# A tail of 54 blocks built from half-blocks, weights as one table row per expert pair, and weight loads moved to SyncE

## The diff under test

- The queue and the rows count in half-blocks of 256. Within the turns a block is still 512 rows of one class. In the tail a block is two halves, each of a class of its own: at most 419 halves in all, of which 312 are taken in the turns, so that the tail has 54 blocks. Each half has its own row load and weight load, and its own matmuls (256 columns in place of 512) and Gelu instructions (8 a block in place of 4).
- The expert weights are stored to DRAM as 28 tables, one for each class, with both experts and the biases in a row; a block's (a half's, in the tail) weights come with one DMA in place of four.
- The tail's bias addition goes from ScalarE (1 instruction of 512) to VectorE (2 of 256).
- Weight loads and table stores are issued by SyncE, in pieces between its first image loads; the tables are stored by 28 DMAs in place of 2. The first image's copies on ScalarE don't wait for the weights any more; TensorE and VectorE prepare the weights between the pair's first and second image. 13 of the 41 clearing DMAs stay in the first turn, behind the table stores, and 28 go to the second.
- The queue is computed over 4 chunks of 128 slots in place of 2; the number of its steps stays (12).

```diff
-BLOCKS = ALL // BLK + CLASSES
+HALF = BLK // 2
+HALVES_MAX = ALL // HALF + CLASSES - 1
-TAIL = BLOCKS - TAIL0
+TAIL = -(-(HALVES_MAX - 2 * TAIL0) // 2)
-TAIL_RING = 8
+TAIL_RING, TAIL_W = 8, 6
...
+                    if n == 0 and a == (0, 1):
+                        load_weights(1)
+                        load_tok(0)
+                        load_experts()
+                    if n == 0 and a == (1, 1):
+                        fill_first()
+                        store_tables()
+                        clear_first()
...
             def load_tail(k):
                 r = k % TAIL_RING
-                load_rows(TAIL0 + k, t_xb[:, r, :, :], t_w1[:, r, :], t_w2[:, r, :, :], S[f"t_rows{r}"], S[f"t_w{r}"])
+                for v in range(2):
+                    load_rows(2 * (TAIL0 + k) + v, HALF, t_xb[:, r, 2 * v:2 * v + 2, :], t_w[:, k % TAIL_W, v, :],
+                              S[f"t_rows{r}"], S[f"t_w{r}"])
...
                 if k >= 1:
-                    pe.wait_ge(S["t_h_ready"], 4 * (k - 1) + 2 * q + 2)
-                for e in range(2):
-                    h = slice(64 * e, 64 * e + 64)
-                    ins = pe.matmul(psum[:, HB0 + 2 * q + e, :], t_w1[h, k % TAIL_RING, 128 * q:128 * q + 128],
-                                    xts[h, k % 2, :], start=True, stop=True)
+                    pe.wait_ge(S["t_h_ready"], 8 * (k - 1) + 4 * q + 4)
+                for v in range(2):
+                    t = slice(HALF * v, HALF * v + HALF)
+                    for e in range(2):
+                        h = slice(64 * e, 64 * e + 64)
+                        ins = pe.matmul(psum[:, HB0 + 2 * q + e, t], t_w1[h, k % TAIL_W, v, 128 * q:128 * q + 128],
+                                        xts[h, k % 2, t], start=True, stop=True)
...
             def pre(n, name, *a):
-                if name == "gs" and isinstance(n, int) and n == 0:
+                if name == "stats" and a == (1, 0) and n == 0:
                     prepare_weights()
...
             def tail(k):
+                if 1 <= k <= TAIL:
+                    dve.wait_ge(S["t_y_half"], 2 * k)
+                    if k >= 3:
+                        dve.wait_ge(*tail_done("t_o_full", k - 3))
+                    for v in range(2):
+                        t = slice(HALF * v, HALF * v + HALF)
+                        ins = dve.tensor_scalar(y_sb[:, (k - 1) % 2, t], psum[:, T_Y[(k - 1) % 2], t],
+                                                t_w1[:, (k - 1) % TAIL_W, v, HID:HID + 1], None, ALU.add)
+                    ins.then_inc(S["t_y_ready"], 1)
```

More of the change, by code:

```diff
@@ L328, in build_program @@
         opened = sb("opened", [128, 1])
-        q_col = sb("q_col", [128, 2, 4])
-        queue = sb("queue", [33, SLOTS], I32)
-        q_pair, q_base = queue[0:2, :], queue[32:33, :]
+        q_col = sb("q_col", [128, CHUNKS, 2])
+        queue = sb("queue", [2, SLOTS], I32)
         xb = sb("xb", [128, RING, BT, RW])
-        w1b = sb("w1b", [128, RING, HID + 1])
-        w2b = sb("w2b", [128, RING, 2, 2 * C + 2])
+        wb = sb("wb", [128, RING, WW])
+        w1b = wb[:, :, 0:W2_AT]
+        w2b = wb[:, :, W2_AT:WW].rearrange("p r (e m) -> p r e m", e=2)
         xts = sb("xts", [128, 2, BLK])
@@ L344, in build_program @@
             .rearrange("p (r t w) -> p r t w", r=TAIL_RING, t=BT)
[L345 to L347 removed]
+        t_w = R[:, :, :].rearrange("p j w -> p (j w)")[:, 0:TAIL_W * 2 * WW] \
+            .rearrange("p (r v m) -> p r v m", r=TAIL_W, v=2)
+        t_w1 = t_w[:, :, :, 0:W2_AT]
+        t_w2 = t_w[:, :, :, W2_AT:WW].rearrange("p r v (e m) -> p r v e m", e=2)
         conv_w = sb("conv_w", [128, 6, C])
@@ L538, in pre @@
             def pre(n, name, *a):
[L539 to L550, removed]
+                if name == "clear" and n > 0:
+                    if n == 1:
                         for c in range(a[0], CLASSES, OPENED):
@@ L553, in pre @@
                     clear(n * OPENED + CLASSES + a[0], "cleared")
+                elif name == "clear" and a[0] == 0:
+                    sp.wait_ge(S["consts_dve"], 1)
+                    load_raw(0, 0, 0)
+                    load_raw(0, 0, 1)
+                    sp.wait_ge(S["consts_dve"], 3)
+                    load_weights(0)
                 if name == "tok" and not (isinstance(n, int) and n == 0):
@@ L563, in pre, with weight @@
                         load_raw(n + i, 1 - i, part)
+                    if n == 0 and a == (0, 1):
[6 more added lines that the diff above has]
+                        clear_first()
+            def weight(dst, src):
+                sp.dma_start(dst, src, allow_slow_non_contiguous=True).then_inc(S["weights_loaded"], 16)
@@ new lines, in expert, with load_weights @@
+            def expert(dst, src):
+                sp.dma_start(dst, src, allow_slow_non_contiguous=True).then_inc(S["experts_loaded"], 16)
+            def load_weights(i):
+                h = slice(64 * i, 64 * i + 64)
+                for w, mat in enumerate((Wq, Wv, Wk, Wr)):
+                    weight(w_raw[h, w, h], mat)
+                weight(conv_raw[h, 0:3, :], conv[i].rearrange("x ci co -> ci x co"))
+                weight(Wg2[h, i, :], Wg)
+                weight(bkr[h, 0:1], bk.rearrange("(c o) -> c o", o=1))
+                weight(bkr[h, 1:2], br.rearrange("(c o) -> c o", o=1))
+                weight(bq_sb[:, h], bq.unsqueeze(0).to_broadcast([LC, 64]))
+                weight(bkr[h, 2:3], bv.rearrange("(c o) -> c o", o=1))
+                if i == 1:
+                    weight(conv_raw[64:128, 3:6, :], conv[2].rearrange("x ci co -> ci x co"))
+                    weight(bg_sb[:, :], bg.unsqueeze(0).to_broadcast([128, E]))
@@ new lines, in load_experts @@
+            def load_experts():
+                expert(w1_raw[0:C, :, 0:HID], W1.rearrange("e d h -> d e h"))
+                expert(w1_raw[0:C, :, HID:HID + 1], b2.rearrange("e (c o) -> c e o", o=1))
+                for q in range(2):
+                    expert(w2_raw[:, :, C * q:C * q + C], W2[:, 128 * q:128 * q + 128, :].rearrange("e p c -> p e c"))
+                    expert(w2_raw[:, :, 2 * C + q:2 * C + q + 1],
+                         b1[:, 128 * q:128 * q + 128].rearrange("e (p o) -> p e o", o=1))
@@ new lines, in store_tables @@
+            def store_tables():
+                sp.wait_ge(S["experts_loaded"], 16 * EXPERT_LOADS)
+                for k in range(1, E):
+                    first = k * (k - 1) // 2
+                    w1_of = w_of[:, 0:W2_AT].rearrange("(c h d) m -> h d c m", c=CLASSES, h=2)[:, :, first:first + k, :]
+                    w2_of = w_of[:, W2_AT:WW].rearrange("(c p) (h m) -> h p c m", c=CLASSES, h=2)[:, :, first:first + k, :]
+                    sp.dma_start(w1_of[0], w1_raw[0:C, 0:k, :]).then_inc(S["tables_stored"], 16)
+                    sp.dma_start(w1_of[1], w1_raw[0:C, k:k + 1, :].to_broadcast([C, k, HID + 1])) \
+                        .then_inc(S["tables_stored"], 16)
+                    sp.dma_start(w2_of[0], w2_raw[:, 0:k, :]).then_inc(S["tables_stored"], 16)
+                    sp.dma_start(w2_of[1], w2_raw[:, k:k + 1, :].to_broadcast([128, k, 2 * C + 2])) \
+                        .then_inc(S["tables_stored"], 16)
@@ L565, in block_rows, with fill_first, clear_first @@
+            def fill_first():
+                sp.wait_ge(S["consts_pool"], POOL_CONSTS)
+                sp.dma_start(block_rows(NO_BLOCK, 1), filler[:, :].unsqueeze(1).to_broadcast([128, BT, RW])) \
+                    .then_inc(S["first_cleared"], 16)
+            def clear_first():
+                sp.wait_ge(S["first_cleared"], 16)
+                for c in range(OPENED):
+                    clear(CLASSES + c, "cleared")
             def block_rows(k, blocks):
@@ L590, in load_tok, with load_rows @@
                 sp.dma_start(x_tok[:, :, :], src).then_inc(S["x_loaded"], 16)
[L592 to L595, removed]
+            def load_rows(k, count, tokens, w, rows_in, w_in):
+                first = sp.value_load(queue[0:1, k:k + 1], min_val=0, max_val=NO_BLOCK * BLK)
+                src = rows[bass.ds(first, count), :].rearrange("(p t) w -> p t w", t=count // 128)
                 sp.dma_start(tokens, src).then_inc(rows_in, 16)
[L597 to L600, removed]
+                of = sp.value_load(queue[1:2, k:k + 1], min_val=0, max_val=(CLASSES - 1) * UNIT)
+                sp.dma_start(w, w_of[bass.ds(of, 128), :]).then_inc(w_in, 16)
             def load_block(q4, r):
-                load_rows(q4 * RING + r, xb[:, r, :, :], w1b[:, r, :], w2b[:, r, :, :], S[f"rows_in{r}"], S[f"w_in{r}"])
+                load_rows(2 * (q4 * RING + r), BLK, xb[:, r, :, :], wb[:, r, :], S[f"rows_in{r}"], S[f"w_in{r}"])
             def begin():
-                sp.wait_ge(S["tables_stored"], 32)
+                sp.wait_ge(S["tables_stored"], 16 * TABLE_STORES)
                 sp.wait_ge(*emptied(FIRST_TURN - 3, "qt"))
@@ L635, in last @@
                 all_scattered(sp, PAIRS)
```

(88 more changed lines are left out.)

113 lines of the change are left out of this document (44 added, 69 removed).

## What the kernel has to compute

```python
# 32 images of 56x56x64; t = tokens of an image
x = x + relu(conv3x3(groupnorm(x), k * 1.001 / (abs(k) + 0.001)))
t = t + attn(layernorm(t))          # softmax over keys along tokens, over queries in heads of 8
xf = layernorm(t)                   # 100,352 tokens x 64
gate = xf @ Wg + bg                 # 8 experts, the best 2 of each token, softmax of the two
for e in range(8):
    h = gelu(xf @ W1[e] + b1[e])    # 64 -> 256
    out = out + w_dense[:, e:e+1] * (h @ W2[e] + b2[e])   # 256 -> 64
t = t + out
```

## Where the time went without the edit

| | before |
|---|---|
| time, median of 3 runs | 3109.68 us (3101.67 to 3114.03) |
| the profiled execution, its own time | 3109.36 us |
| its span in the trace | 3107.6 us |
| busy share PE / DVE / ACT / POOL | 87% / 72% / 62% / 60% |
| chain that ended last, by engine | PE 38%, DVE 28%, issue 13%, POOL 8%, ACT 8% |

### One profiled run, no edit

How to read it: one execution, slowest core, us unless ns; L and a number is a source line. 1 busy time by engine, 2 the same in 40 slices (tenths; PEclk the granted TensorE clock), 3 DMA queues, 4 the chain that set the end, 5 groups by cost and what they waited for, 6 DMA issues and landing times.

```text
span 3107.6 us, 61067 instructions
## 1 busy us (share of the span) xinstructions
PE 2695.7 (87%) x19054; PEld 1425.2 (46%) x19054; DVE 2226.8 (72%) x5060; ACT 1929.2 (62%) x3314; POOL 1857.4 (60%) x1837
## 2 busy tenths in 40 slices
PE   2896786989999999999999999999999977599996
PEld 1554454545444445454545454545555442133442
DVE  3578888797978888888888787979696865123222
ACT  1353353557767676767667676766666656378884
POOL 0014354446675757575757575757666675767777
PEclk8987887999999999999999999999999989799998
DMA  8404143251616262534344453526251413244442
GB/s 226 122 29 110 45 110 91 70 149 57 188 57 182 66 173 78 163 89 151 100 139 114 127 127 114 140 90 160 61 169 50 141 49 88 77 125 132 126 109 56
DMA packets 406800, 345.84 MB, mean 111 GB/s; under 512 B 258189, under 2 KB 347028, under 8 KB 400656
## 3 DMA queue, kind: packets, MB, share of 16 engines
q1 hardware_dynamic: 343632, 260.62, 30.9%
q0 software_dynamic: 53760, 78.84, 7.6%
q10 hardware_dynamic: 9088, 2.47, 0.5%
HBM read 261.66 MB, written 147.47 MB: 132 GB/s over the span
## 4 chain that ended last, share of the span: by engine, by line
PE 38%; DVE 28%; issue 13%; POOL 8%; ACT 8%; SPq 2%; DMA 1%; ACTq 1%; DVEq 0%; POOLq 0%
PE psum L983 10%; POOL out L734 6%; PE psum L1075 5%; PE psum L1084 4%; PE psum L1006 3%; ACT xpad L811 3%; PE psum L1036 3%; POOL rows L728 2%; PE psum L1052 2%; PE psum L993 2%; DVE lnv L1261 2%; DVE bns L1434 2%; DVE QT L1331 2%; PE psum L998 1%; PE psum L1093 1%
## 5 line engine op out<-in xcount | busy, mean ns | idle before, releaser
L728 POOL DMA_INDIRECT rows<-R,place_at x784 | 806.3, 1028 | 395.1 <-issue 279.5
L734 POOL DMA_INDIRECT out<-o_sb,xb x624 | 649.3, 1041 | 439.4 <-DVE o_sb L1570 240.9
L983 PE MATMUL psum<-xpad,conv_w 128*64 128x392 f32 x3072 | 539.3, 503 | 23.8 <-ACT xpad L811 23.7
L887 ACT ACTIVATE h_sb<-psum,w2b 128x512 f32<-128x512 f32 x624 | 394.6, 684 | 184.6 <-PE psum L1075 166.4
L1075 PE MATMUL psum<-xts,w1b 64*128 64x512 f32 x1248 | 358.6, 652 | 21.1 <-ACT h_sb L887 21.0
L983 PEld LDWEIGHTS psum<-xpad,conv_w 128*64 128x64 f32 x3072 | 219.0, 138 | 335.7 <-issue 335.0
L1084 PE MATMUL psum<-h_sb,w2b 128*64 128x512 f32 x1248 | 327.9, 622 | 19.0 <-ACT h_sb L887 18.2
L734 POOL DMA_INDIRECT out<-o_sb,xpad x272 | 268.8, 988 | 96.9 <-issue 83.5
L710 POOL TENSOR_TENSOR QT<-QT,q_sum 112x512 f32<-112x512 f32 x112 | 120.9, 1094 | 289.2 <-DVE q_sum L1517 288.8
L1006 PE MATMUL psum<-WT,conv_y 128*112 128x256 f32 x896 | 226.9, 391 | 33.8 <-DVE QT L1492 23.7
L970 PE MATMUL psum<-ident,raw 112*128 112x112 f32 x896 | 135.7, 293 | 111.1 <-DVE x_tok L1473 39.8
(11 more groups left out here) (230 smaller groups left out, 5202.6 us busy)
## 6 DMA issues: line engine op xcount, KB each, us to landing
rows<-rows SPq DMA_DIRECT2D x236, 264.0 KB, 6.3
xb<-rows SPq DMA_DIRECT2D x156, 264.0 KB
x_tok<-in_x SPq DMA_DIRECT2D x16, 1568.0 KB
w2b<-w2x SPq DMA_DIRECT2D x312, 65.0 KB
w1b<-w1x SPq DMA_DIRECT2D x312, 64.2 KB
xpad<-rows SPq DMA_DIRECT2D x68, 264.0 KB, 2.7
raw<-in_x SPq DMA_DIRECT2D x32, 448.0 KB
raw<-in_x SPq DMA_DIRECT2D x32, 440.0 KB
```

The lines of the kernel that those rows point to most:

```text
L728: pool.indirect_dma_start(rows[:, :], bass.IndirectOffsetOnAxis(ap=place_at[:, j:j + 1], axis=0), R[:, j, :], None) \
L734: pool.indirect_dma_start(out_rows, bass.IndirectOffsetOnAxis(ap=block_rows[:, t, COL_ID:COL_ID + 1].bitcast(U32), axis=0), tokens[:, t, : ...
L887: act.activation(h_sb[:, e, q, :], psum[:, HB0 + e, :], ACT.Gelu, bias=w2b[:, i, e, 2 * C + q:2 * C + q + 1]).then_inc(S["h_ready"], 1)
L983: ins = pe.matmul(dst[64 * i:64 * i + 64, 0:CBL], conv_w[:, t, :], xpad[:, i, r0:r0 + CROWS, dx:dx + HW], start=(t == 0), stop=(t == 5))
```

## Measured

New time over old: 0.9745, so faster.

The kernel after takes 3029.57 us (median of 4 runs, 3022.25 to 3030.93) against 3106.77 us of the kernel before in the same session: a ratio of 0.9745, 95% interval 0.9718 to 0.9772. That is 77 us less by the medians and 79 by the ratio. The profiled execution took 3030.93 us, the longest of the four, with a span of 3029.2 us.

A forecast was written before the change was run, and what follows sets the result against it. The prediction took GpSimd's output scatters to bound the tail, with TensorE close behind. From 3109.7 us it took 73 for 14 tail blocks, added 4 for dearer matmuls and took 16 for the start: 3024 us, range 3003 to 3056.

The forecast's parts named there:

- The tail sets the gain: Tail: GpSimd's scatters set its length; 14 of 68 blocks go at 5.2 us each, 73 us less.
- The price of a tail block: Tail: four GpSimd scatters at 1.30 us make 5.2 us a block; 3 to 5 us taken back for dearer matmuls.
- TensorE close behind: Tail: TensorE, 192 of 200 us busy, at perhaps 5.6 us a block ends about where GpSimd does.
- ScalarE about even, VectorE with room: Tail: ScalarE, 163 of 200 us busy, trades its bias for Gelu overhead; VectorE, at 60 of 200, has room.
- The start, 16 us sooner because ScalarE no longer waits: Kernel start: first image copied while weights load, so the first convolution, at 74.6 us, starts about 16 us sooner.
- In the turns, changes cancel: Turns: longer queue steps and fewer weight DMAs about cancel; no time counted.
- The sum: Whole kernel: 3109.7 - 73 + 4 - 16 = 3024 us.
- The way to a slower kernel: Tail: 256-column matmuls cost as much as 512, a block about 9.1 us, total about 3230 us; slower: chance 0.04.

## Looking back

### Why the prediction was right, and where its steps were not

The forecast was 3024 us in a range of 3003 to 3056; measured were 3029.57 us against 3106.77 before, 0.9745 (0.9718 to 0.9772).

- **The tail sets the gain: right, and it is the main cause.** The step said that 14 of 68 blocks go, each worth four scatters of GpSimd at 1.30 us. With the tail set back to 68 blocks in the new kernel, and nothing else changed, the time went from 3029.6 to 3096.2 us: 67 of the 77 us gained are the block count. The 14 added blocks wrote no output and cost as much as the others, so the price isn't the output's data; rows and weights they loaded all the same.
- **The price of a tail block: right in kind, short in size.** The step took 5.2 us and 3 to 5 us in all for dearer matmuls. In the traces the tail's scatters went from 354.2 us (271 intervals of 1.307 us) to 289.7 us (215 of 1.347 us), 64.5 us less and not 73 - 4 = 69. The 215 intervals at 0.040 us more are 8.6 us. They come from a change of the engine that sets the pace: a block of the old tail took 5.15 us in the median, GpSimd's four scatters back to back, and one of the new tail takes 5.36 us, with four scatters and also with one of the four left out.
- **TensorE close behind: right, and in the new tail it is in front.** It was put at perhaps 5.6 us a block and runs at 5.36, with about 0.2 us of it waiting for ScalarE's Gelu. With one of the four scatters of each tail block left out, the tail's scatters took 283.8 in place of 289.7 us, and GpSimd waited for VectorE's result in nearly every block, 1.8 us each. With four scatters GpSimd has 0.2 us a block to spare. It spends them in the first 14 blocks waiting for VectorE's result (its first scatter starts 0.87 us behind VectorE's last addition, as in the run with one left out), and otherwise in longer scatters (1.018 us in the mean, 0.989 before): 47 of 216 took over 1.0 us, and all 47 started while VectorE was in one of a block's last two additions. The moved bias isn't one of them; with the bias back on ScalarE the scatter stayed at 1.021 us. What a shorter TensorE chain alone would bring wasn't measured; down to the 5.15 us of four scatters it is 0.2 us a block, an estimate of about 11 us.
- **ScalarE about even, VectorE with room: right, but the move itself did nothing.** With the bias back on ScalarE the tail's scatters took 289.9 us and the kernel 3022.2 us, no more than with it on VectorE.
- **The start, 16 us sooner because ScalarE no longer waits: wrong.** The convolution did start at 62.2 in place of 74.6 us. But with ScalarE issuing and awaiting every weight load again it started at 63.9 us and the kernel took 3020.9 us, no more than after. The convolution moves because the token load, the filler and the clears are no longer issued ahead of the last weight loads: with that order alone changed in the old kernel it started at 65.1 us. Which of the three transfers matters wasn't tried. In the time that order brought 0.05%, in an interval from 0.2% faster to 0.1% slower. And part of the 12.4 us was handed back one turn later in the trace of after, where the second pair's image load was issued at 107.7 us, behind table stores and clears. At VectorE's first rank scan of tokens, 216.7 in place of 226.1 us, 3.8 us were left of it; the other 5.6 us of that difference go with TensorE's granted clock, 0.58 and 0.52 in two stretches of the old trace and 1.00 in the new one. In a second trace of the old start the convolution began at 71.1 and the scan at 218.9 us, so part of either difference is one trace against another. A forecast of 16 us in the time was too much; the one run that moved the start alone allows at most 6 us.
- **In the turns, changes cancel: wrong.** The 15 turns took 10.9 us less in the traces. TensorE's granted clock fell to half behind a wait of 1.53 us for VectorE in six of ten turns before, and in one of ten after, where that wait is mostly 1.30 us. With four spare transposes put into the wait in the old kernel, and nothing else, the falls were gone, the 15 turns took 9.7 us less and the time went to 3093.4 us, 0.9961 (0.9946 to 0.9976). The prediction had no term for it. Why the wait is shorter after wasn't settled.
- **The sum** came out 6 us low: the unforeseen gain in the turns stands against the overrated start, the dearer tail blocks, and 4.6 us more between the last scatter and the end, which were not explained. That the total lies so near is in part luck: the 10.9 us in the turns, which it didn't have, cover nearly all that the tail and the start fell short. The way to a slower kernel, matmuls of half the columns at the full price, didn't occur: 2.29 us of hidden matmuls a block against 2.03, and 1.95 against 1.94 of output matmuls.

### What to carry to other kernels

Where every padded iteration costs an engine its instructions (here indirect scatters that are paid whether or not they move a row), cutting padded iterations pays at the stretch's measured price, and setting the count back in the new kernel prices it in one run. Then leave out part of the work that seemed to set the pace: if the pace stays, as 5.36 us a block did here, another engine sets it. Before crediting an earlier start to the wait that was removed, put the wait back in the new kernel: the transfers issued ahead may be what moved, and two traces of one start differed by 5.8 us in it. Sums of mean durations overstate an engine's load where its instructions overlap; take busy time over count.

### What was not expected of the hardware

TensorE was busy 1383 of 1467 us, and yet behind a wait of 1.53 us its granted clock went to the 1.2 GHz level in six of ten turns, so that four matmuls took 3.24 in place of 1.74 us; in the other four it kept 2.4 GHz behind the same wait. Spare transposes in the wait left no fall in ten turns. A scatter's 0.98 us of GpSimd and the 0.30 us gap behind it are the same with 0.00 MB moved as with full blocks. But a scatter that starts inside one of VectorE's two additions of 256 elements (0.42 us each, both operands and the result in SBUF) takes longer, up to 1.2 us: over the tails of eight traces, 252 of the 261 that start 0.04 to 0.32 us behind an addition's start take over 1.0 us, and none of the other 1637 does, those that start inside VectorE's instructions on PSUM among them. With one scatter of four left out, only one of 162 starts inside an addition, and the mean scatter is 0.985 us. Why an addition holds a scatter wasn't tested.
